# Routing the first three batches of a mixture layer inside the last attention block

## What was changed

Inside the last block (batch 3, head group 7) the rows of batches 0 to 2, six of the eight tiles, are loaded early, normalised, transposed, gated, chosen, placed and scattered, at set steps of the block; the shared expert's gate and up weights are split there too. The preparation of query weights for a next block is left out of that block. Behind it only batch 3's two tiles are routed, read straight from SBUF, between the products of the shared expert. The choice uses an operation that gives the eight largest of a row and one that gives their indices; the sigmoid is computed from the exponential. Tiles, expert loop and final gather are as before. The diff, cut to its core:

```diff
 RING1 = 8
+EARLY = TOK - QT
 FILLS = 4
-WK = TOPK
+WK = 2
 SHARED = 4
...
+        ROWS_IN = {t: 3 + t for t in range(EARLY)}
+        ROWS_NORMED = {t: t // 2 for t in range(EARLY)}
+        ROWS_X = {t: 2 + t for t in range(EARLY)}
+        ROOT_READY, LOGITS_AT, CHOICE_AT, PLACES_AT = 9, 9, 11, 14
+        ROUTE = {"X": ROWS_X, "L": {0: LOGITS_AT}, "N": {0: PLACES_AT}}
+        SHARED_HIGHS = {10: 0, 11: 1, 12: 2, 13: 3}
+        SCATTERS_FIRST = 2
...
-            run(KVH - 1, plan, more, more)
+            run(KVH - 1, plan if more else Plan(ROUTE), more, more)
...
+        xe = spare(wq_at, EARLY, D)
+        shared_raw = [raw_w[:, 1, :], spare(wq_at + EARLY * D, KT * INNER)]
...
+                if more:
+                    load_block(KVH - 1, n)
+                else:
+                    sp.wait_ge(pe_q, B * KVH * QT)
+                    for i in range(B - 1):
+                        sp.dma_start(xe[:, i * QT:(i + 1) * QT, :], rows_of(x_mid[i])).then_inc(dma_xst, 16)
+                    sp.dma_start(gate_sb, gate_t).then_inc(dma_gate, 16)
+                    sp.dma_start(bias_sb, gate_bias).then_inc(dma_gate, 16)
+                    sp.dma_start(shared_raw[1], wu[E1]).then_inc(dma_wgu[0], 16)
+                    load(n, 1, raw_w[:, 1, :], wo[KVH - 1, 0])
+                    load(n + 1, 0, raw_w[:, 0, :], wo[KVH - 1, 1])
+                    load(n + 2, 1, shared_raw[0], wg[E1])
...
-            for b in range(B):
-                if b == B - 1:
-                    sp.wait_ge(dma_x_out, (2 * B - 1) * 16)
-                    sp.wait_ge(pe_y, B * UNITS * QT + YP0)
+            for b in range(B - 1):
                 sp.dma_start(x_all[:, b * QT:(b + 1) * QT, :],
                              x_mid[b].rearrange("t p d -> p t d")).then_inc(dma_x[b], 16)
-            sp.wait_ge(pool_split, B * KVH * SPLITB + SPLIT0)
-            sp.dma_start(gate_sb, gate_t).then_inc(dma_gate, 16)
-            sp.dma_start(bias_sb, gate_bias).then_inc(dma_gate, 16)
+            sp.wait_ge(pe_y, B * UNITS * QT + YP0)
...
+            def root_of_rows(first, end, tmp_n):
+                pool.wait_ge(dve_var, B * LN_PER_B * QT + end)
+                inverse_root(rstd[:, first:end], mv[:, first:end, 1], 1.0, EPS, tmp_n).then_inc(pool_rstd, 1)
+            def row_splits(t):
+                cols = slice(t * P, (t + 1) * P)
+                pool.wait_ge(act_xg, t + 1)
+                pool.tensor_copy(xnT_all[0][:, :, cols], xnT_g[t]).then_inc(pool_xnT, 1)
+                pool.wait_ge(pool_xnT, XNT0 + 2 * t + 1)
+                pool.tensor_tensor(xnT_all[1][:, :, cols], xnT_g[t], raw(xnT_all[0][:, :, cols]),
+                                   ALU.subtract).then_inc(pool_xnT, 1)
+            def gu_lows(s, pieces):
+                for i in pieces:
+                    cols = slice(512 * i, 512 * i + 512)
+                    pool.wait_ge(act_whg, 4 * s + i + 1)
+                    pool.tensor_tensor(ew[s % 2][1][:, cols], gu_raw(s, i), raw(ew[s % 2][0][:, cols]),
+                                       ALU.subtract).then_inc(pool_wl, 1)
+            def scatter(t):
+                for k in range(TOPK):
+                    pool.indirect_dma_start(
+                        out=xs_d.rearrange("r q p c -> (r q p) c"),
+                        out_offset=bass.IndirectOffsetOnAxis(ap=slot_i[:, t, k:k + 1].bitcast(U32), axis=0),
+                        in_=xrow(t), in_offset=None).then_inc(dma_sc[t // EARLY], 16)
...
+                    last_block = route and not edge
+                    if last_block:
+                        for slot in range(2):
+                            pool.wait_ge(dma_raw[slot], ld + 48)
+                        pool.sem_inc(pool_split, 2)
...
+                        root_of_rows(0, EARLY, m + 1)
...
+                    if last_block:
+                        for t in range(EARLY):
+                            row_splits(t)
+                        split_o(1, 0, ld + 64, m + 2, [0])
+                        gu_lows(0, range(4))
+                        pool.wait_ge(dve_slot, 1)
+                        for t in range(SCATTERS_FIRST):
+                            scatter(t)
+                        split_o(1, 0, ld + 64, m + 2, [1])
+                        for t in range(SCATTERS_FIRST, EARLY):
+                            scatter(t)
+                        root_of_rows(EARLY, TOK, m + 5)
+                        number(tile_num, [[1, TILES]], 0, 0)
+                        return
...
+            pool.wait_ge(dve_slot, 2)
+            for t in range(EARLY, TOK):
+                scatter(t)
...
+                def route(s, ring_free):
+                    for t in placed(ROWS_X, s):
+                        ring_free(("X", t))
+                        x_transposes(t, plan.bank(("X", t)))
+                    if s == LOGITS_AT:
+                        ring_free(("L", 0))
+                        gate_logits(range(EARLY), plan.bank(("L", 0)))
+                    if s == PLACES_AT:
+                        ring_free(("N", 0))
+                        positions(0, EARLY, plan.bank(("N", 0)))
+                units(u0_, plan, b, g, next_block if more else None, None if more or g < KVH - 1 else route)
+            def x_transposes(t, bank):
+                pe.wait_ge(dve_xnat, t + 1)
+                for k in range(KT):
+                    ins = pe.transpose(ps[:, bank, k * P:(k + 1) * P], xrow(t)[:, k * P:(k + 1) * P], ident)
+                ins.then_inc(pe_mx, 1)
+            def gate_logits(tiles, bank):
+                pe.wait_ge(dma_gate, WDKV0 + 32)
+                for n, t in enumerate(tiles):
+                    pe.wait_ge(act_xg, t + 1)
+                    for k in range(KT):
+                        ins = pe.matmul(ps[:, bank, n * E1:(n + 1) * E1], xnT_g[t][:, k, :], gate_sb[:, k, :],
+                                        start=(k == 0), stop=(k == KT - 1))
+                ins.then_inc(pe_lg, 1)
+            def positions(first, end, bank):
+                pe.wait_ge(dve_sel, 1 if first == 0 else 2)
+                pe.wait_ge(pool_num, 4)
+                n = (end - first) * E1
+                for i, left in enumerate((tri128, ones)):
+                    ins = pe.matmul(ps[:, bank, i * P:i * P + n], left,
+                                    sel[:, first:end, :].rearrange("p t e -> p (t e)"), start=True, stop=True)
+                ins.then_inc(pe_lg, 1)
...
+                if n == 0:
+                    pe.wait_ge(pool_wl, 4)
+                    pe.wait_ge(pool_xnT, XNT0 + 2 * EARLY)
+                if c:
+                    pe.wait_ge(dve_xlo, QT)
...
-            pe.wait_ge(act_lg, 1)
-            pe.wait_ge(pool_wl, 4)
             shared_up(0)
+            for t in range(EARLY, TOK):
+                x_transposes(t, T[t - EARLY])
+            gate_logits(range(EARLY, TOK), Y)
             shared_up(1)
-            positions()
+            positions(EARLY, TOK, U)
             shared_up(2)
             shared_up(3)
...
+                def route(s):
+                    for t in placed(ROWS_X, s - 1):
+                        rows_exact(t, plan.bank(("X", t)))
+                    if s == LOGITS_AT + 1:
+                        gate_exps(0, EARLY, plan.bank(("L", 0)))
+                    if s in SHARED_HIGHS:
+                        gu_highs(0, [SHARED_HIGHS[s]])
...
-            gu_highs(0)
-            for t in range(TOK):
-                act.wait_ge(pe_mx, t + 1)
-                src = ps[:, T[t % 2], :].rearrange("p (k s) -> p k s", s=P)
-                copy(xnT_all[0][:, :, t * P:(t + 1) * P], src).then_inc(act_xhi, 1)
-                if t >= 2:
-                    act.wait_ge(pe_lg, t - 1)
-                copy(xnT_g[t % 2], src).then_inc(act_xg, 1)
-            act.wait_ge(pe_lg, TOK)
-            act.activation(sc, ps[:, Y, 0:TOK * E1].rearrange("p (t e) -> p t e", e=E1),
-                           ACT.Sigmoid).then_inc(act_lg, 1)
+            act.wait_ge(dve_y, B * UNITS * QT + Y0)
+            for q in range(QT):
+                copy(x_all[:, EARLY + q, :], xb[:, q, :])
+            for t in range(EARLY, TOK):
+                rows_exact(t, T[t - EARLY])
+            for t in range(EARLY, TOK):
+                act.wait_ge(act_xg, t + 1)
+                copy(xnT_all[0][:, :, t * P:(t + 1) * P], xnT_g[t]).then_inc(act_xhi, 1)
+            gate_exps(EARLY, TOK, Y)
...
+                    if last_block:
+                        for i in placed(ROWS_IN, t):
+                            row_stats(i)
+                        if t == ROOT_READY:
+                            row_spreads(0, EARLY)
...
+                def route(s):
+                    for t in placed(ROWS_NORMED, s):
+                        row_normed(t)
+                    if s == CHOICE_AT:
+                        choices(0, EARLY)
+                    if s == PLACES_AT + 1:
+                        places(0, EARLY, plan.bank(("N", 0)))
...
+            def choices(first, end):
```

(180 more changed lines are left out.)

176 lines of the change are left out of this document (81 added, 95 removed).

## What the kernel has to compute

```python
B, S, D = 4, 256, 512          # rows x, context of 1601 keys
x = x + _L0_xattn_ref(_layernorm(x), ctx_4096, ...)
x = x + _L0_ffn_ref(_layernorm(x), ...)
x = x + _L1_xattn_ref(_layernorm(x), ctx_4096, ...)   # 32 heads, 8 key/value heads
x = x + _L1_ffn_ref(_layernorm(x), ...)

def _L1_ffn_ref(hidden_states, gate_w, bias, Wg, Wu, Wd, Sg, Su, Sd):
    x = hidden_states.reshape(-1, 512)
    scores = jax.nn.sigmoid(x @ gate_w.T) + bias              # 16 experts
    topk_w, topk_idx = jax.lax.top_k(scores, 4)
    topk_w = topk_w / (jnp.sum(topk_w, axis=-1, keepdims=True) + 1e-20)
    cw = jnp.sum(jax.nn.one_hot(topk_idx, 16) * topk_w[..., None], axis=1)
    g = jnp.einsum('th,eih->eti', x, Wg)                      # inner width 256
    u = jnp.einsum('th,eih->eti', x, Wu)
    zw = jax.nn.silu(g) * u * cw.T[:, :, None]
    out = jnp.einsum('eti,ehi->th', zw, Wd)
    return out + jax.nn.silu(x @ Sg.T) * (x @ Su.T) @ Sd.T    # shared expert
```

## Baseline

| | us |
|---|---|
| median of 3 runs | 3805.03 (3804.58 to 3807.69) |
| the profiled execution | 3807.0, span 3805.3 |
| TensorE busy (PE) | 3591.1, 94% of the span |
| VectorE (DVE) / ScalarE (ACT) / GpSimd (POOL) busy | 2450.4 / 2170.5 / 1479.0 |

### Profiler output for the unedited kernel

How to read it: one execution, slowest core, us unless ns; L and a number is a source line. 1 busy time by engine, 2 the same in 40 slices (tenths; PEclk the granted TensorE clock), 3 DMA queues, 4 the chain that set the end, 5 groups by cost and what they waited for, 6 DMA issues and landing times.

```text
span 3805.3 us, 76891 instructions
## 1 busy us (share of the span) xinstructions
PE 3591.1 (94%) x24444; PEld 3230.7 (85%) x24444; DVE 2450.4 (64%) x4998; ACT 2170.5 (57%) x5217; POOL 1479.0 (39%) x1929
## 2 busy tenths in 40 slices
PE   7999998899999999999999999999999999968994
PEld 5777775899999899999989999998999999857993
DVE  5666674666666666666666666666666666664554
ACT  4888894555555555555555555555555555525772
POOL 4778797222222332222233222223322222226555
PEclk9999999999999999999999999999999999979997
DMA  9690000200110110011011001101110011027886
GB/s 353 261 315 1 35 1 23 79 28 28 36 41 28 68 46 28 28 36 41 28 68 41 32 28 33 44 28 68 40 33 28 28 44 33 23 91 248 283 281 199
DMA packets 99018, 302.00 MB, mean 79 GB/s; under 512 B 12080, under 2 KB 12080, under 8 KB 98096
## 3 DMA queue, kind: packets, MB, share of 16 engines
q1 hardware_dynamic: 93744, 283.29, 21.9%
q0 software_dynamic: 5120, 16.78, 1.3%
HBM read 233.45 MB, written 100.66 MB: 88 GB/s over the span
## 4 chain that ended last, share of the span: by engine, by line
PE 86%; issue 4%; DVE 4%; POOL 3%; ACT 1%; DMA 1%; DVEq 0%; SPq 0%; POOLq 0%; ACTq 0%
PE ps L1011 59%; PE ps L1348 9%; PE ps L1131 2%; PE ps L1112 2%; PE ps L1091 2%; PE ps L1132 2%; PE ps L1126 1%; PE ps L1155 1%; PE ps L1450 1%; DVE arena_r L2014 1%; POOL xs_d L988 1%; PE ps L1465 1%; PE ps L1269 1%; ACT arena_r L1640 1%; DVE arena_f L2062 1%
## 5 line engine op out<-in xcount | busy, mean ns | idle before, releaser
L1011 PE MATMUL ps<-arena_r 128*128 128x256 f32 (+3 forms) x17364 | 2696.5, 308 | 42.0 <-DVE arena_r L2014 15.4
L1011 PEld LDWEIGHTS ps<-arena_r 128*128 128x128 f32 (+1 forms) x17364 | 2360.2, 188 | 198.2 <-DVE arena_r L2014 23.3
L1640 ACT ACTIVATE arena_r<-ps 128x512 fp32r<-128x512 f32 (+6 forms) x1608 | 738.2, 476 | 697.1 <-PE ps L1348 377.4
L2014 DVE TENSOR_TENSOR arena_r<-ps,arena_r 128x512 fp32r<-128x512 f32 (+4 forms) x1532 | 792.1, 530 | 508.5 <-ACT arena_r L1640 497.3
L2062 DVE CUSTOM_DVE_ANT_0 arena_f<-ps,arena_f 128x801 f32<-128x801 f32 (+1 forms) x512 | 523.3, 1022 | 259.9 <-PE ps L1011 237.6
L793 POOL CAST arena_r<-arena_f 128x512 fp32r<-128x512 f32 x196 | 121.1, 618 | 1124.8 <-PE ps L1011 965.8
L1348 PE MATMUL ps<-arena_f 128*128 128x128 f32 (+1 forms) x3328 | 505.5, 274 | 39.7 <-DVE arena_r L2014 21.2
L1774 ACT ACTIVATE arena_f<-arena_f 128x1601 f32<-128x1601 f32 x256 | 418.0, 1633 | 129.5 <-DVE arena_f L2066 129.2
L1348 PEld LDWEIGHTS ps<-arena_f 128*128 128x128 f32 (+1 forms) x3328 | 378.7, 140 | 59.4 <-DVE arena_r L2014 31.4
L1640 ACT ACTIVATE arena_r<-arena_f 128x512 fp32r<-128x512 f32 (+1 forms) x749 | 386.4, 538 | 68.5 <-DVE arena_f L2499 35.1
L2088 DVE TENSOR_REDUCE arena_f<-ps 128x1 f32<-128x800 f32 (+1 forms) x256 | 252.1, 990 | 156.7 <-PE ps L1091 153.7
(11 more groups left out here) (176 smaller groups left out, 3113.5 us busy)
## 6 DMA issues: line engine op xcount, KB each, us to landing
xs_d<-arena_f SPq DMA_DIRECT2D x33, 1024.0 KB, 13.9
arena_f<-in_wq SPq DMA_DIRECT2D x66, 512.0 KB, 3.6
arena_f<-in_wo SPq DMA_DIRECT2D x64, 512.0 KB, 3.5
spare<-in_ctx_t SPq DMA_DIRECT2D x32, 800.5 KB, 8.3
arena_f<-in_wg SPq DMA_DIRECT2D x32, 512.0 KB, 4.8
arena_f<-in_wu SPq DMA_DIRECT2D x32, 512.0 KB, 5.7
arena_f<-in_wd SPq DMA_DIRECT2D x32, 512.0 KB, 3.7
arena_f<-xs_d SPq DMA_DIRECT2D x31, 512.0 KB, 4.0
```

Source lines behind the costliest of these rows:

```text
L1011: ins = pe.matmul(dst, left[a], right[c], start=start and n == 0, stop=stop and n == len(parts) - 1)
L1640: return act.activation(dst, src, ACT.Copy, **kw)
L2014: return dve.tensor_tensor(dst, src, raw(hi), ALU.subtract)
```

## On the chip

Run time went down by 0.82%.

| | before | after |
|---|---|---|
| median, us | 3805.18 (4 runs, 3804.58 to 3807.69) | 3774.37 (4 runs, 3772.36 to 3776.77) |
| ratio to before | | 0.9918, 95% interval 0.9901 to 0.9935 |
| profiled execution, span | 3807.0, 3805.3 | 3772.36, 3770.3 |

The kernel is 30.8 us faster, where 53 were forecast; 3774.37 lies 3.4 us above the range.

A forecast was written before the change was run, and what follows sets the result against it. TensorE was taken to bound the kernel through the last block, then placing a 116 us stretch. That stretch becomes 53 (63 gained), less about 10 in the block: net 53 us, so 3752 us, range 3738 to 3771.

The forecast's parts named there:

- the 116 us behind the last block: From last attention output's addition to first expert products: ended by placing, that is normalisation, logits, ranks and 32 scatters; becomes 53 us.
- TensorE then sets the end of the stretch: Behind the last block: with 8 scatters left and the shared expert begun at once, TensorE takes about 53 us.
- an estimated 12 for batch 3's transposes, logits and waits: Behind the last block: 12 us of TensorE time added to the shared expert's 41, giving about 53.
- The router's chain: Behind the last block: about 24 us to slots, 10 of scatters, 3 to land, loading and splitting; ends near TensorE's time.
- The 41 us: Behind the last block: the shared expert's 144 products at 0.284 us each, from 48 products that took 13.62 us.
- The price of the last block: Inside the last block: some 7 us of TensorE work plus 4 of stalls, about 10 after dropped query-weight preparation.
- 4 of stalls: Inside the last block: an estimated 4 us, as three banks serve more uses and VectorE's choice delays splits TensorE wants.
- the dropped query preparation: In the last block: leaving out query weights' preparation brings the 7 and 4 us to about 10.
- The rival: In the block: row-load waits or scatters blocking an output-weight split stall TensorE over 65 us; 3815 us; slower given 0.02.
- The forecast had 3: Behind the last block: 3 us for the last scatters to land, within the router's chain.

## Afterwards

### Why the prediction was right in direction and wrong in size

**Main cause of the gain.** The forecast said that the 116 us behind the last block were set by routing and scattering and that early scatters would take that off. That was right. Before, TensorE waited 15.4 us there for batch 3's normalised rows, 14.3 for the choice and 14.6 for the scattered rows; after the change 9.8 us are left of the first and nothing of the other two, and the stretch fell from 114.8 to 60.1 us. The normalisation of batch 3 needs reciprocal roots from GpSimd, which also issues the scatters. With all 32 scatters put back behind the block, and the roots waiting for none of them, the kernel took 3787.97 us; with 24 of them inside the block and the roots almost as free, 3762.61. So 25.4 us are the scatters' worth. The other 19.8 us of that kernel's gain over before (3807.79) come from the rest of the change, which was not taken apart: six of eight tiles routed ahead, no round trip of batch 3 through memory, the shared expert begun at once, the new choice. The traces show where much of it lies: TensorE's own transposes and logits behind the block took 21.2 us before, at half the clock, and 5.5 after.

**Main cause of the shortfall, first half.** The step that failed was "TensorE then sets the end of the stretch", 53 us: 41 for the shared expert's products and an estimated 12 for batch 3's transposes, logits and waits. It gave no price to the order of GpSimd's program. GpSimd took its instructions in that order, and the change puts batch 3's reciprocal root behind all 24 early scatters. They and one weight split between them took from 3352.89 to 3385.1, while the statistics that the root needs were ready at 3373.8: TensorE stood still for 9.8 us, and the stretch took 60.1 us. The router's chain, forecast at about 24 us up to batch 3's slots (its rows' places in the buffer), took 28.8, of which the root waited 11.3. Computing the root after 16 of the 24 scatters, with nothing else changed, brought the stretch to 46.6 us and the kernel to 3762.61 us, a gain of 45.2 instead of 30.8. The gap cost more than its length: the clock fell in it, and batch 3's logits took 3.50 us instead of 1.93, the next 24 products 7.15 instead of 5.56.

That the stretch came as near to 53 as 60.1 is partly luck. The 41 us were 0.284 for each of 144 products, taken from 48 products of the kernel before whose first five us ran at a clock of 0.50. At full clock, in the run with the earlier root, 24 of them took 5.56 us, 0.232 each, so 33 us for all. This term was some 8 us too high and hid most of the gap.

**Main cause of the shortfall, second half.** The price of the last block was set at 10 us: 7 of TensorE's work and 4 of stalls, less the dropped query preparation. It was 18.5 us in the changed kernel's trace and 20.1 to 21.9 in three other traces with the same products on TensorE. In the forecast's terms, by the changed kernel's trace: TensorE's own work was 9.6 us instead of 7 (row transposes 3.6, the lump of logits for six tiles, 24 products recorded as 48 passes, 5.6, places 0.4); the stalls were the other 8.9 instead of 4, the term mis-sized most; and the dropped preparation gave back nothing that shows, as up to the first twelve transposes the block took as long as before, to 0.1 us, with the rows' statistics in its place. The stalls are waits for VectorE's splits, 7.4 us in the block against 2.1 before, and something that the forecast did not have: the granted clock fell to half at the end of the lump, and the products behind it took some 2.6 us longer. With a quarter of the passes the lump took 1.4 us, the clock stayed at 1.00 and the kernel took 3767.34 us; but the block still cost 14.7 us, as waits for VectorE's splits that the low clock had covered came to light, 10.1 us in all. Spreading VectorE's normalisation over twice the steps took 0.8 us off the 6.6 that the row transposes cost with their waits.

**The sum.** Forecast: 116 - 53 - 10 = 53 us. In the two traces: 114.8 - 60.1 - 18.5 - 0.9 (the block began later) = 35.3, against 35.0 of span. The medians differ by 30.8, as the trace before was slower than its median and the changed kernel's trace its quickest of four. The forecast ends its stretch at products that it takes for the first expert tile's; they are the third group of 24, the second tile's, in both kernels, so the difference is not touched.

**The rival.** The strongest way to lose, over 65 us of stalls in the block by late row loads or a blocked output-weight split, did not come about. The rows' statistics were taken within the key and value tiles without lengthening them. GpSimd's scatters blocked something, but behind the block: the root.

**What stays open.** What delays the splits that TensorE waits for between the row transposes (normalisation, copies or the rotation of three banks) was not settled. Nor was the choice by the eight largest tried alone in the old place; from the traces it takes 3.1 us for two tiles and 5.3 for six, while the old comparison of all pairs spent 11.4 us in its five widest steps (2.3 us each) for eight.

### What to carry to other kernels

When work moves ahead into the shadow of another stage, walk each engine's program in order and ask what now stands behind it: an engine that is 39% busy over the span can still hold a 1 us operation for 11 us at the only moment that counts. Price work that is put into a stage bound by TensorE by what it does to the neighbours too, the waits of the engines that feed it and the clock of the products behind it, not by its own duration alone. A chain that ended last by 0.3 us names one of two paths that end together; only moving one of them shows which is worth something.

### What the runs showed of the hardware

- The granted clock fell while TensorE was busy without a break. In the changed kernel it was 0.84 and then 0.59, between full (2.4 GHz) and half (1.2 GHz), over the twelve us from 3330, of which TensorE was busy 11.4, the first part with products of 16 columns. With 12 such passes instead of 48 it stayed at 1.00 though TensorE was busy less, 8.6 us of the same twelve. In the kernel before, TensorE was busy all ten us from 3377 with transposes and products of 16 columns, at 0.50. The Trainium skill, TensorE: Matmul & The Clock Gate, Part 1, says that a gate on the clock follows how busy the engine has been; by the busy time of these records alone one would have expected no fall here, so the page's rule and the busy column together did not tell this stretch, and the measured clock decides.
- The same 48 passes took different times from execution to execution. From the first pass to the next product they spent 8.6 us with the roots between the scatters, 6.6 with all scatters behind the block, 7.7 with one row normalised in a step, and 5.6 in the changed kernel. The fall comes at another point of the lump: with the roots between, the clock was at 0.50 in the three us from 3332, inside the lump (3329.75 to 3338.30); in the changed kernel it was at 1.00 from 3331 to 3334 and at 0.51 only from 3334, where the lump ends (3334.58). That fits the spread of 4.4 us among the changed kernel's four runs, but no run shows that it is the cause.
- The last scatters took 6.9 us from issue to landing in the changed kernel (6.89) and with the roots between (6.93), where the first expert's weights were being loaded beside them, and 2.71 before and with all scatters behind, where those loads had been issued over 30 us before. The forecast had 3. No run moved these loads alone.
